# Ordering graph edges by source: a sorting network on VectorE in place of 391 record scatters

**Trace summary.** How to read it: one execution, slowest core, us unless ns; L and a number is a source line. 1 busy time by engine, 2 the same in 40 slices (tenths; PEclk the granted TensorE clock), 3 DMA queues, 4 the chain that set the end, 5 groups by cost and what they waited for, 6 DMA issues and landing times.

```text
span 5367.2 us, 50258 instructions
## 1 busy us (share of the span) xinstructions
PE 2950.8 (55%) x13944; PEld 2139.7 (40%) x13944; DVE 2282.5 (43%) x3401; ACT 1328.9 (25%) x4056; POOL 3827.0 (71%) x4028
## 2 busy tenths in 40 slices
PE   0325566456665366653466652666642656656556
PEld 0124454234443344542344531665641333333334
DVE  3447756345554332321233233444443443443444
ACT  0112121111221212111111211455522333333333
POOL 4777776777777777777777774777736777777772
PEclk9767766666666556655566665888866777777778
DMA  3234445244446233352333351344352322323343
GB/s 104 48 98 131 132 134 111 68 126 134 134 135 85 46 69 70 69 66 38 65 69 69 70 55 39 105 105 106 103 58 69 83 79 79 83 78 80 83 75 82
DMA packets 386617, 460.55 MB, mean 86 GB/s; under 512 B 127591, under 2 KB 302021, under 8 KB 386213
## 3 DMA queue, kind: packets, MB, share of 16 engines
q0 software_dynamic: 152480, 329.25, 29.0%
q1 hardware_dynamic: 233858, 128.07, 8.1%
HBM read 375.20 MB, written 81.77 MB: 85 GB/s over the span
## 4 chain that ended last, share of the span: by engine, by line
POOL 65%; issue 22%; DVE 6%; PE 2%; DMA 2%; ACT 2%; SPq 0%; DVEq 0%; POOLq 0%; ACTq 0%
POOL R L679 40%; POOL R L709 8%; POOL rec_src L690 7%; POOL R L683 6%; POOL T4S L656 2%; ACT R L812 2%; DVE R L1506 1%; DMA R<-in_L_gnn_rel_emb,T4S 1%; PE bank L1046 1%; DMA R<-table_q,REC 1%; DVE R L1502 1%; DVE SCR L1519 1%; DVE SCR L1504 1%; PE bank L977 0%; POOL rowinfo L649 0%
## 5 line engine op out<-in xcount | busy, mean ns | idle before, releaser
L679 POOL DMA_INDIRECT R<-table,IDX x2460 | 2332.6, 948 | 838.1 <-issue 748.7
L1046 PE MATMUL bank<-R,OH 128*128 128x136 f32 (+2 forms) x4920 | 1412.2, 442 | 486.6 <-issue 314.3
L1046 PEld LDWEIGHTS bank<-R,OH 128*128 128x128 f32 x4920 | 978.1, 283 | 701.0 <-issue 475.5
L784 ACT ACTIVATE OS<-bank 128x136 f32<-128x136 f32 (+2 forms) x615 | 199.5, 324 | 2432.9 <-PE bank L1059 1304.7
L1019 PE MATMUL bank<-ident,RMB 128*128 128x128 f32 x615 | 160.5, 411 | 1055.3 <-DVE RMB L1532 1055.3
L709 POOL DMA_INDIRECT R<-table_q,REC x488 | 466.2, 955 | 201.4 <-issue 147.8
L683 POOL DMA_INDIRECT R<-in_L_gnn_rel_emb,T4S x492 | 464.3, 944 | 149.9 <-issue 146.6
L1019 PEld LDWEIGHTS bank<-ident,RMB 128*128 128x128 f32 x615 | 102.6, 204 | 1080.1 <-DVE RMB L1532 1079.0
L690 POOL DMA_INDIRECT rec_src<-SREC,SADDR x391 | 386.1, 988 | 141.9 <-issue 118.9
L1506 DVE TENSOR_TENSOR R<-bank,R 128x2048 f32<-128x2048 f32 (+1 forms) x93 | 211.5, 2274 | 381.7 <-DMA R<-table,IDX 380.6
L1497 DVE TENSOR_TENSOR SCR<-bank,R 128x16 f32<-128x16 f32 (+1 forms) x62 | 11.5, 186 | 805.5 <-DMA R<-table,IDX 805.5
(11 more groups left out here) (259 smaller groups left out, 4465.2 us busy)
## 6 DMA issues: line engine op xcount, KB each, us to landing
R<-table,IDX POOLq DMA_INDIRECT x2460
outd<-OS SPq DMA_DIRECT2D x123, 193.5 KB
outd<-OS SPq DMA_DIRECT2D x246, 68.0 KB
outd<-OS SPq DMA_DIRECT2D x246, 64.5 KB
QW<-qtable SPq DMA_DIRECT2D x246, 64.0 KB
QW<-table SPq DMA_DIRECT2D x123, 64.0 KB
R<-in_L_gnn_rel_emb,T4S POOLq DMA_INDIRECT x492
R<-table_q,REC POOLq DMA_INDIRECT x488, 2.8
```

Of the source, the lines that this page charges most:

```text
L679: nc.gpsimd.indirect_dma_start(out=kv[:, t - b * BT, s, 0:width], out_offset=None, in_=table[l][:, :], in_offset=bass.IndirectOffsetOnAxis ...
L784: nc.scalar.activation(OS[:, t % 4, 0:w], ps_o[t % 2][:, 0:w], ACT.Copy).then_inc(S["os"], 1)
L1046: last = nc.tensor.matmul(ps_o[t % 2][:, 0:w], OH[:, g % 5, i, :], wv[:, i * W + s, :, :].rearrange("p h c -> p (h c)"), start=(s == 0), s ...
```

**Timings so far.**

| | before |
|---|---|
| busy share of the span: PE, DVE, ACT, POOL | 55%, 43%, 25%, 71% |
| chain that ended last: POOL, issue, DVE | 65%, 22%, 6% |
| POOL gathers of the layers, L679 | 2460, 2332.6 us busy, 948 ns each, and 748.7 us of issue between them |
| POOL scatters, L690 | 391, 386.1 us busy, and 141.9 us idle before them, of which 118.9 us issue and 23.0 us waiting for DVE |
| last gather of layer 0 starts, last store of the table of layer 1 starts | 914.2 us, 1025.9 us |
| first windows of layer 2, which wait for its table, start | 1793.4 us |
| first scatter after layers 0, 1, 2, 3 | 938.1, 1678.9, 2419.8, 3160.5 us |

**Task.**

```python
q, k, v = (qkv[:, 0], qkv[:, 1], qkv[:, 2])
src, tgt = edge_index[0], edge_index[1]
scores = jnp.clip(jnp.sum(q[src] * k[tgt], axis=-1) * SCALE, -10.0, 10.0)
exp_att = jnp.exp(scores)
att_sum = jax.ops.segment_sum(exp_att, src, num_segments=n)
out = jax.ops.segment_sum(exp_att[..., None] * v[tgt], src, num_segments=n)
out = out / (att_sum[..., None] + 1e-08)
```

**Change tried.** An edge becomes one number, `src * 4096 + dst`, and the 50,000 numbers, padded to 65,536, are sorted as a matrix of 128 partitions x 512 by a network of compare-exchange stages on DVE during layer 0, at the end of each batch: 45 stages within the lanes in batches 1 to 7, then 14 turns in batches 7 to 20, in which PE transposes the matrix and ACT copies it back, with 91 stages between them in all. Each stage is a minimum and a maximum of 128 x 256 elements. SP stores the sorted keys. Group starts are counted in layer 1 and batch starts computed in layer 2. Ahead of layer 3, SP loads the 512 consecutive keys of each of the 122 batches with a DMA at a computed address each, between the stores of that layer's table and its first query windows. PE transposes these after layer 3 and DVE splits them into gather indices and local node numbers. The scatters, `rec_src` and its reload are removed.

```diff
-QT = (QB + 1) * BT
-SC = -(-E // P)
-STAIL = E - (P - 1) * SC
-PADKEY = (NTL + 2) * P
-NBIN = NTL + 1
+NSORT = 512
+PADKEY = float(2 ** 24 - 1)
+HALF = 2 ** 12
+PHASES = 16
+LANES = 9
...
+        turn_from, cur = [], (LANES * (LANES + 1) // 2) % 2
+        for k in range(LANES + 1, PHASES + 1):
+            turn_from.append(cur)
+            cur = (1 - cur + k - LANES) % 2
+            turn_from.append(cur)
+            cur = (1 - cur + LANES) % 2
+        in_order = cur
+        TURN0 = 7
+        N_TURNS = len(turn_from)
...
+                    if l == 0 and b == TURN0 + N_TURNS + 1:
+                        sp.wait_ge(s_sorted, 1)
+                        sp.dma_start(sorted_keys.rearrange("(p c) -> p c", p=P), SX[in_order][:]).then_inc(s_sortedw, 16)
...
+            def keys_of_batches():
+                sp.wait_ge(s_off, 1)
+                sp.wait_ge(s_sortedw, 16)
+                for n in range(QB):
+                    sp.load([regs[0]], OFFI[0:1, n:n + 1])
+                    first = sp.snap(regs[0], min_val=0, max_val=P * NSORT - SLOTS)
+                    sp.dma_start(SX[1 - in_order][n:n + 1, :],
+                                 sorted_keys[bass.ds(first, SLOTS)].rearrange("(a c) -> a c", a=1)).then_inc(s_kb, 16)
+
             for p in range(4):
                 for c in range(NG):
                     tables(p, c)
+                if p == 3:
+                    keys_of_batches()
                 row_layer(p, p)
-            sp.wait_ge(s_sscat, 16 * SC)
-            sp.dma_start(REC2[:].rearrange("p t f -> p (t f)"),
-                         rec_src.rearrange("(p t) f -> p (t f)", p=P)).then_inc(s_srec, 16)
...
-            def keyed(columns):
-                for c in columns:
-                    nc.gpsimd.indirect_dma_start(
-                        out=rec_src[:, :], out_offset=bass.IndirectOffsetOnAxis(ap=SADDR[:, c:c + 1], axis=0),
-                        in_=SREC[:, c, :], in_offset=None).then_inc(s_sscat, 16)
-
             for l in range(4):
                 tabled_all(l)
                 for b in range(NB):
                     gather(l, b)
-                if l == 0:
-                    pool.wait_ge(s_sfill, 16)
-                    pool.wait_ge(s_spos, 1)
-                keyed(SCATTERS[l])
 
             tabled_all(4)
-            pool.wait_ge(s_srec, 16)
+            pool.wait_ge(s_nls, 1)
             for n in range(QB):
                 if n >= 6:
                     pool.wait_ge(Q["wt"], n - 5)
                 for t in range(BT):
                     nc.gpsimd.indirect_dma_start(
                         out=q_edges(n)[:, t, :], out_offset=None, in_=table_q[:, :],
-                        in_offset=bass.IndirectOffsetOnAxis(ap=REC2[:, n * BT + t, 0:1], axis=0)
+                        in_offset=bass.IndirectOffsetOnAxis(ap=QDST[:, n, t:t + 1], axis=0)
...
+                        if l == 0 and 0 <= b - TURN0 < N_TURNS:
+                            n = b - TURN0
+                            act.wait_ge(s_turnps, n + 1)
+                            nc.scalar.activation(SX[1 - turn_from[n]][:], ps_rt[:], ACT.Copy).then_inc(s_turned, 1)
...
+                    if l == 0 and 0 <= b - 1 - TURN0 < N_TURNS:
+                        pe.wait_ge(s_turned, b - TURN0)
...
+                    if l == 0 and 0 <= b - TURN0 < N_TURNS:
+                        n = b - TURN0
+                        pe.wait_ge(S["exf"], b)
+                        pe.wait_ge(s_turn, n + 1)
+                        for q in range(4):
+                            last = nc.tensor.transpose(ps_rt[:, q * P:(q + 1) * P],
+                                                       SX[turn_from[n]][:, q * P:(q + 1) * P], ident[:])
+                        last.then_inc(s_turnps, 1)
                 if kind != "kg":
...
+                if p == 2:
+                    pe.wait_ge(s_snb, 1)
+                    nc.tensor.matmul(psum[2][:, 0:NTL], ones[:], SNB[:, 0:NTL], start=True,
+                                     stop=True).then_inc(s_sps, 1)
...
+            pe.wait_ge(s_kb, 16 * QB)
+            for q in range(BT):
+                last = nc.tensor.transpose(psum[2][:, q * P:(q + 1) * P], SX[1 - in_order][:, q * P:(q + 1) * P],
+                                           ident[:])
+            last.then_inc(s_kbps, 1)
...
+            cur, stages, turns = [0], [0], [0]
+
+            def stage_done(last):
+                stages[0] += 1
+                last.then_inc(s_stage, 1)
+                dve.wait_ge(s_stage, stages[0])
+                cur[0] = 1 - cur[0]
+
+            def halves(size, mirrored):
+                half = size // 2
+                v, w = (SX[k][:].rearrange("p (n s) -> p n s", s=size) for k in (cur[0], 1 - cur[0]))
+                step = -1 if mirrored else 1
+                return v[:, :, 0:half], v[:, :, half:][:, :, ::step], w[:, :, 0:half], w[:, :, half:][:, :, ::step]
+
+            def compared(size, mirrored=False):
+                lo, hi, lo_out, hi_out = halves(size, mirrored)
+                tt(lo_out, lo, hi, ALU.min)
+                stage_done(tt(hi_out, lo, hi, ALU.max))
+
+            def sort_keys_made():
+                link(nc.vector.memset(SX[0][:], PADKEY))
+                link(stt(SX[0][0:EP, 0:EC], K3[:, 1, 0:EC], float(HALF), K3[:, 0, 0:EC], ALU.mult, ALU.add))
+                link(copy(ROWI[:], row[:]))
+                for k in range(PHASES - LANES + 1):
+                    link(ts(SIGNI[:, k:k + 1], ROWI[:], k, 1, ALU.logical_shift_right, ALU.bitwise_and))
+                link(ts(SIGN[:], SIGNI[:], -2.0, 1.0, ALU.mult, ALU.add))
+                link(ts(SX[0][:], SX[0][:], SIGN[:, 0:1], None, ALU.mult))
+                link(tt(SIGN[:, 0:PHASES - LANES], SIGN[:, 0:PHASES - LANES], SIGN[:, 1:], ALU.mult))
+
+            lanes = [(2 ** k, True) if d == k else (2 ** d, False) for k in range(1, LANES + 1) for d in range(k, 0, -1)]
+
+            def directed(k):
+                ts(SX[cur[0]][:], SX[cur[0]][:], SIGN[:, k - LANES - 1:k - LANES], None, ALU.mult).then_inc(s_turn, 1)
+
+            def turned():
+                turns[0] += 1
+                dve.wait_ge(s_turned, turns[0])
+                cur[0] = 1 - cur[0]
+
+            def keys_sorted(b):
+                if b == 0:
+                    sort_keys_made()
+                elif b <= TURN0:
+                    for size, mirrored in lanes[(b - 1) * len(lanes) // TURN0:b * len(lanes) // TURN0]:
+                        compared(size, mirrored)
+                    if b == TURN0:
+                        directed(LANES + 1)
+                elif b <= TURN0 + N_TURNS:
+                    k = LANES + 1 + (b - TURN0 - 1) // 2
+                    turned()
+                    if (b - TURN0) % 2:
+                        for d in range(k - LANES, 0, -1):
+                            compared(2 ** d)
+                        dve.sem_inc(s_turn, 1)
+                    else:
+                        for d in range(LANES, 0, -1):
+                            compared(2 ** d)
+                        if k < PHASES:
+                            directed(k + 1)
+                        else:
+                            dve.sem_inc(s_sorted, 1)
...
             def bin_counted(n):
-                link(ts(SHOT[:], SBIN[:], float(n), None, ALU.is_equal))
-                link(scan(SCUM[:], SHOT[:], SHOT[:], 0.0, ALU.add, ALU.max))
-                link(copy(SNB[:, n:n + 1], SCUM[:, SC - 1:SC]))
-                link(tt(SHOT[:], SHOT[:], SCUM[:], ALU.mult))
-                link(tt(SRANK[:], SRANK[:], SHOT[:], ALU.add))
-
-            def bins_begin():
+                link(ts(SX[1 - in_order][:], SX[in_order][:], float(n * P * HALF), None, ALU.is_lt))
+                link(reduce_(SNB[:, n:n + 1], SX[1 - in_order][:], X, ALU.add))
+
+            def bins_begun():
...
+            def keyed_by_source(l, b):
+                if l == 0:
+                    keys_sorted(b)
+                elif l == 1:
+                    if b < NTL:
+                        bin_counted(b)
+                    if b == NTL:
+                        dve.sem_inc(s_snb, 1)
+                elif l == 2:
+                    if b == 1:
+                        bins_placed()
+                    if 2 <= b < NTL + 2:
+                        batches_reach(b - 2)
+                    if b == NTL + 2:
+                        batches_placed()
+
+            def batch_keys():
+                dve.wait_ge(s_kbps, 1)
+                link(copy(QKEY[:].rearrange("p n t -> p t n"),
+                          psum[2][:].rearrange("p (t n) -> p t n", t=BT)[:, :, 0:QB]))
+                link(ts(QDST[:], QKEY[:], HALF - 1, None, ALU.bitwise_and))
+                link(ts(QDST[:], QDST[:], N - 1, None, ALU.min))
+                link(ts(QSRC[:], QKEY[:], 12, None, ALU.logical_shift_right))
+                stt(NLS[:].rearrange("p (n t) -> p n t", t=BT), GIDF[:].unsqueeze(2).broadcast_to([P, QB, BT]), float(P),
```

(72 more changed lines are left out.)

**Forecast.** The prediction took POOL, issuing gathers back to back within layers and scatters between them, to bound the kernel. Gains of 43 + 12 + 8 + 45 = 108 us, the 8 left after the key loads, gave 5268 us, range 5222 to 5312.

**Effect.** The kernel now needs 2.4% less time.

The kernel with the sorting network takes 5246.76 us (median of four runs, 5241.65 to 5249.88); the kernel before took 5375.44 us (5373.40 to 5379.94) beside it. The ratio is 0.9759 with a 95% interval of 0.9742 to 0.9775: 128.7 us faster. The profiled execution has a span of 5239.7 us, 127.5 us less than the 5367.2 us before.

What follows compares the result with a forecast made beforehand.

Steps and rivals of the forecast that it cites:

- Each boundary counts by itself: Between layers: removing 391 scatters frees about 528 us of POOL, but other work runs beneath them, so gains differ per boundary.
- The gain after layer 0: Boundary after layer 0: last table store at 1025.9 us, gathers at 1062.82; with less DVE bookkeeping, about 43 us won.
- that after layer 2: Boundary after layer 2: windows that wait for the table begin at 2478.35, gathers at 2546.16; 68 us won.
- The 10 us of bookkeeping on DVE: Tail of layer 0: it loses some 10 us of bookkeeping on DVE, counted within the 43 us won there.
- 12 us won after layer 1: Boundary after layer 1: windows that wait for the table begin at 1793.4, 12 us before the gathers at 1805.47.
- 45 us after layer 3, won from SP's order: After layer 3: table stores stand behind the last scatter; freed, the node phase is stored by about 3295, not 3340.
- The 122 key loads take 95 us of SP and cost POOL 60 us: Ahead of layer 3's first windows: loads need about 95 us on SP; POOL fills three buffers, then stands still about 60.
- Layer 0 pays little for the sorting: Layer 0: 136 stages of about 0.85 us, 116 us over 21 batches, fit where DVE waited for gathers.
- The stronger danger: Layer 0: stages costing twice as much make DVE bound it, losing 120 us and more, about 5400 us; slower 0.08.

**Why the prediction was right, and by how much its terms were off.**

The forecast was 5268 us, 108 us faster, within 5222 to 5312; 5246.76 us were measured. The main cause is that POOL, which paces the kernel with its gathers, no longer issues 391 scatters between the layers. Those scatters took 528 us of POOL with their issue and a first wait of 23 us, but most of this lay over work that had to be done anyway: the four gaps, each from the last gather of one stage to the first of the next, shrank by 45.7, 30.3, 68.0 and 52.5 us, 196.5 in all. With the scatters alone taken out of the kernel before, the gaps shrank by 173.5 us and the kernel took 5173.5 us for 5372.0. The change gives 75.7 us back to one new wait of POOL within layer 3: the loads of the sorted keys hold up the loads that this layer starts with.

Point by point:

- *Each boundary counts by itself, and is worth what the scatters outlast the next table.* Right. The gain after layer 0 was put at 43 us and came to 45.7, that after layer 2 at 68 and came to 68.0; a single gap differs by a few us between kernels that are alike there, so the second hit is closer than the method is good for. The 10 us of bookkeeping on DVE that left the tail of layer 0 fit the runs: with the scatters out and the bookkeeping in, that gap was 113.8 us, in the kernels that sort instead 102.0 to 106.8.
- *12 us won after layer 1.* Mis-sized: 30.3 us. The forecast took the arrival of the next table, seen 114.8 us after the last gather, as fixed; with the change POOL had it 96.6 us after. What moved is when the layer's last gathers land: their rows were usable 18.6 us after POOL had issued the last of them, with the change 5.6 us after. The scatters were not to blame: without them the gap was still 109.7 us, and with all of them in place and only one store moved, the table could be read 110.6 us after the last gather. What moved the landing is the length of one tensor, which is declared ahead of the tables and which the change made shorter: with it alone put back to its old length the gap was 110.6 us and the kernel took 5259.9 us for 5246.8. This is the largest error of the sum, 18 us; 14 of them go with the tensor's length, and the other 4 are no more than two executions of the same work differ by (114.8 and 110.6 us).
- *45 us after layer 3, won from SP's order.* Right in mechanism and a little low: 52.5 us. With the scatters kept and only the table's stores put ahead of SP's wait for them, the kernel took 5325.5 us for 5372.0, 46.5 us faster.
- *The 122 key loads take 95 us of SP and cost POOL 60 us.* Right in mechanism, mis-sized: 117.7 us and 75.7 us. The rate was read from twelve window loads in 9.83 us, 0.82 us each, by which 122 loads come to 100 us and not 95. Key loads are also dearer: they start 0.97 us apart, window loads 0.86. That POOL stands still because of the loads' place, and not of the loads, is shown by the kernel in which SP issues four of them in each batch of layer 3: the wait was gone, and it took 5162.7 us.
- *Layer 0 pays little for the sorting.* Right. A stage, one minimum and one maximum on DVE, was put at 0.85 us and took 0.79. The layer's gathers end at 914.5 us (915.1 before). With the 136 stages left out they ended at 907.5 us, the attention began 2.4 us earlier, and the kernel took 5235.4 us for 5246.8; by these two readings the stages cost 2 or 11 us, but the slot counting that they replace had held up the gathers as much. The stronger danger, stages at twice that price, did not come about, but the room was small: a batch with nine stages took 20.4 us, its gathers 20.

The errors partly cancelled: 108 us forecast against 120.8 in the gaps, where the gains after layers 0, 1 and 3 came out 3, 18 and 7.5 us higher and the key loads cost 16 us more. Another 5.8 us came after the attention's first gather and were not traced to a cause.

**What to carry to other kernels.**

When an engine that paces the kernel is relieved at a boundary between stages, count what it hides there, not what it does: 528 us of scatters were worth 174 us by themselves. After layers 0 and 2 a boundary's worth could be read off, to within 3 us, as the time by which the engine outlasted the store that its next work waits for; after layer 1 this missed by 18 us, because that store itself came sooner. Then look at every queue that the change adds to: 122 small loads placed ahead of the next stage's first loads made the engine wait for 75.7 us, and left no such wait when four of them followed each batch. And look for in-order queues that wait for the slow work without needing it: 46.5 us could be had by moving one store ahead of one wait.

**What the runs showed of the hardware that was not expected.**

The length of a tensor that the gathers never touch changed how fast they land: with 503,808 bytes declared ahead of the tables the last gathers of layer 1 were usable 17.8 us after their issue, with 262,144 bytes 5.6 us. Only the last three of the layer's 31 batches show it: their rows were usable 7.6, 14.3 and 17.8 us after the issue with the long tensor, 3.8, 6.1 and 5.6 us with the short one, those of the first 28 batches 1.8 to 2.8 us with either. In layer 0, which gathers from another table, the last three batches took no more than 7.3 us with either length. With 50,000 edges on 3125 nodes and four to a row, some 4.4 rows a node or 13,700 of 15,700 are in use by an estimate, so those batches hold padding rows; why these land late from one place and not from another was not tried.

POOL's own rows show nothing of it: a gather takes 0.94 or 0.95 us there in all three kernels. The Trainium skill says why, on the page "Perfetto Trace Analysis", section "DMA Instruction — SWDGE (GPSIMD)": the profiled end of such an instruction is the end of descriptor generation and not of the data movement. The traces here agree: rows of 0.95 us whose data came 5.6 or 18.6 us later.

A DMA with a computed address keeps SP for 0.97 us, in a long row or a short one: 122 key loads last 117.74 us from the first start to the last end, and four last 3.2 us, of which one load's own row is 0.26 to 0.28 us. The twelve window loads, in 9.83 us with rows of 0.34 us, start 0.86 us apart. Dividing a row of loads by their number makes short rows look cheaper than they are.
